# Feed-forward stage of a decoder layer: another order of the steps on each engine

## The chip, the cores and the metric

The kernel runs on one core of a Trainium2 chip. The metric is device time in microseconds (us), from the first to the last instruction of the core and the little that lies around it; lower is better. Engines are called as in the profile: PE (TensorE), DVE (VectorE), ACT (ScalarE), POOL (GpSimd) and SP, which only issues transfers here.

## What is computed

One decoder layer on 2048 tokens of width 512 (32 sequences of 64): self-attention, cross-attention, feed-forward, each behind a layer norm and with a residual add. Only the feed-forward stage is touched:

```python
Wg, Wu, Wd = dequant(gate_q, gate_s), dequant(up_q, up_s), dequant(down_q, down_s)   # int4 values, a scale per 128 inputs
gate_score = silu(einsum('bsh,ih->bsi', x, Wg))            # x: layer norm of the residual, H = 512, I = 1792
intermediate = gate_score * einsum('bsh,ih->bsi', x, Wu)
return einsum('bsi,hi->bsh', intermediate, Wd)             # added to the residual
```

## The kernel before

`feed_forward` (line 1429) cuts the tokens into 4 groups of 512 (GROUPS; a group is 4 tiles of 128 tokens) and the 1792 hidden features into R = 14 blocks of 128. A **unit** u is one block for one group: 56 units, u = 14 * group + block.

Operands are kept at near float32 precision by splitting them into a high and a low part of a faster matmul type (fp32r): x into xt_h, xt_l; the hidden tile into h_h, h_l; the down weight into wd_h, wd_l. For each unit:

- "gate": 4 products of 128 inputs each (k = 0 to 3), 2 matmuls per product (L1568, L1569), each into a PSUM bank of its own out of a ring of 4. A bank is read with its scale: ACT reads products 0 and 2 into two accumulators (L1598), DVE reads 1 and 3 and adds them on (L1653). POOL adds the two accumulators (L1644, the gate sum). ACT applies silu in place (L1631).
- "up": the same with the other weight; POOL's add is the up sum.
- "hidden": DVE multiplies silu(gate) by up (L1681), ACT copies the product to h_h (L1625), DVE subtracts to get h_l (L1685).
- "y": 4 tiles of 3 matmuls (L105 to L107) that add the unit's share to four PSUM banks over 14 units; then DVE adds the banks to the residual (L1696) and SP stores it.

So PE has 28 matmuls of 512 columns in each unit. The weights arrive as int32. While group 0 runs, a "w" step converts those of one block: ACT casts the gate weight (L1611), POOL the up weight (L1639), DVE multiplies the down weight with its scales (L1672), ACT copies it to wd_h (L1613), DVE subtracts to get wd_l (L1674). SP loads three blocks ahead (L1528 to L1539): the loads of block r are issued when gate cast, up cast and wd_h of block r - 3 are done, and the scales of r when L1672 of r - 2 is done.

Layer norm works on tiles: "ln" is the normalisation on DVE (L1663), "lnT" four PE transposes (L1555), ACT's copy to xt_h (L1607) and DVE's subtraction to xt_l (L1667). The four tiles of group 0 come in a prologue; those of the next group are done in units 6 to 9 of a group ("ln units": u = 6 to 9, 20 to 23, 34 to 37).

Every engine runs through the same hand-written list `steps` (L1470 to L1487) in order, picks the kinds that concern it, and waits on semaphores. So the order of an engine's instructions is the order of the list and, within one kind, of that engine's branch. Before, step u has gate(u), hidden(u - 1), first half of y(u - 2), up(u), second half of y(u - 2), w(u + 2), lnT. Within "hidden", DVE has the product, the read of product 3 of the next gate, then h_l. Within "up", ACT has:

```python
evict(kind, n, 0)
act.wait_ge(s_sum.sem, s_sum.at(0, 2 * n))
nc.scalar.activation(halves(n, 0)[0], halves(n, 0)[0], ACT.Silu).then_inc(s_sg.sem, 1)
evict(kind, n, 2)
```

Of the kernel before, what the change touches and what calls it, by code (L numbers as in the profile page):

```python
# [20 lines left out]
GROUP = 4  # L21
# [1407 lines left out]
def feed_forward(nc, at, io, out, m):  # L1429
# [4 lines left out]
    R = FR_TILES  # L1434
    UNITS = GROUPS * R
# [12 lines left out]
    with ExitStack() as ctx:  # L1448
# [17 lines left out]
        rstd = m["ffn_rstd"]  # L1466
        block = ctx.enter_context(nc.Block())

        LN_AT = (6, 7, 8, 9)
        steps = [("rstd", 0)] + [x for n in range(GROUP) for x in (("ln", n), ("lnT", n))]  # L1470
        steps += [("w", 0), ("w", 1)]
        for u in range(UNITS + 2):
            tg, r = divmod(u, R)
            ln = [tg * 4 + 4 + LN_AT.index(r)] if r in LN_AT and tg + 1 < GROUPS else []
            if u < UNITS:
                steps += [("ln", t) for t in ln] + [("gate", u)]
            if 1 <= u <= UNITS:
                steps.append(("hidden", u - 1))
            if u >= 2:
                steps += [("y", 2 * (u - 2))]  # L1480
            if u < UNITS:
                steps += [("up", u)]
            if u >= 2:
                steps += [("y", 2 * (u - 2) + 1)]
            if u + 2 < R:
                steps.append(("w", u + 2))
            steps += [("lnT", t) for t in ln]  # L1487

        ring = []
        for kind, n in steps:  # L1490
# [5 lines left out]
        def bank(*use):  # L1496
            return psG[ring.index(use) % 4]
# [12 lines left out]
        def halves(u, side):  # L1510
            o = (u % 2 * 4 + 2 * side) * GT
            return acc[:, o:o + GT], acc[:, o + GT:o + 2 * GT]
# [5 lines left out]
        def scale(r, side, k):  # L1518
            c = (r * 2 + side) * KT + k
            return gu_s[:, c:c + 1]  # L1520
# [72 lines left out]
        @block.scalar  # L1593
        def _(act):
            def evict(kind, n, k):
                side = kind == "up"
                act.wait_ge(s_P.sem, s_P.at(0, n * 8 + 4 * side + k))
                nc.scalar.activation(halves(n, side)[k // 2], bank(kind, n, k)[:, :], ACT.Copy, scale=scale(n % R, side, k)  # L1598
                                     ).then_inc(s_a.sem, 1)

            act.wait_ge(gu_s_in.sem, gu_s_in.at(0, 0))
            for kind, n in steps:
                if kind == "rstd":
                    rstd.scalar(act)
                if kind == "lnT":
                    act.wait_ge(s_xp.sem, s_xp.at(0, n))
                    nc.scalar.activation(tile_half(xt_h, n), bank(kind, n)[:, :].rearrange("p (k t) -> p k t", k=KT),  # L1607
                                         ACT.Copy).then_inc(s_xh.sem, 1)
                if kind == "w":
                    act.wait_ge(g_in[n % LOADS].sem, g_in[n % LOADS].at(0, n // LOADS))  # L1610
                    nc.scalar.activation(wt(wg, n), wt(wg_i, n), ACT.Copy).then_inc(s_wg.sem, 1)  # L1611
                    act.wait_ge(s_w32.sem, s_w32.at(0, n))
                    nc.scalar.activation(wt(wd_h, n), wt(wd_f, n), ACT.Copy).then_inc(s_wh.sem, 1)  # L1613
                if kind == "gate":
                    if n >= 2:
                        act.wait_ge(s_sg.sem, s_sg.at(0, n - 2))
                        act.wait_ge(s_hf.sem, s_hf.at(0, n - 2))
                    evict(kind, n, 0)
                    evict(kind, n, 2)
                if kind == "hidden":  # L1620
                    act.wait_ge(s_hf.sem, s_hf.at(0, n))
                    if n >= 3:
                        read, event = used(n - 3)
                        act.wait_ge(read.sem, read.at(0, event))
                    nc.scalar.activation(hid(h_h, n), halves(n, 1)[0], ACT.Copy).then_inc(s_hh.sem, 1)  # L1625
                if kind == "up":
                    if n >= 2:
                        act.wait_ge(s_hl.sem, s_hl.at(0, n - 2))
                    evict(kind, n, 0)
                    act.wait_ge(s_sum.sem, s_sum.at(0, 2 * n))  # L1630
                    nc.scalar.activation(halves(n, 0)[0], halves(n, 0)[0], ACT.Silu).then_inc(s_sg.sem, 1)  # L1631
                    evict(kind, n, 2)

        @block.gpsimd
        def _(pool):
            for kind, n in steps:
                if kind == "w":
                    pool.wait_ge(u_in[n % LOADS].sem, u_in[n % LOADS].at(0, n // LOADS))
                    nc.gpsimd.tensor_copy(wt(wu, n), wt(wu_i, n)).then_inc(s_wu.sem, 1)  # L1639
                if kind in ("gate", "up"):  # L1640
                    side = kind == "up"
                    a, b = halves(n, side)
                    pool.wait_ge(s_d.sem, s_d.at(0, n * 4 + 2 * side + 1))
                    nc.gpsimd.tensor_tensor(a, a, b, ALU.add).then_inc(s_sum.sem, 1)  # L1644

        @block.vector
        def _(v):
            def evict(kind, n, k):
                side = kind == "up"
                v.wait_ge(s_P.sem, s_P.at(0, n * 8 + 4 * side + k))  # L1650
                v.wait_ge(s_a.sem, s_a.at(0, n * 4 + 2 * side + k // 2))
                half = halves(n, side)[k // 2]
                nc.vector.scalar_tensor_tensor(half, bank(kind, n, k)[:, :], scale(n % R, side, k), half, ALU.mult, ALU.add  # L1653
                                               ).then_inc(s_d.sem, 1)

            v.wait_ge(gu_s_in.sem, gu_s_in.at(0, 0))
            for kind, n in steps:
                if kind == "rstd":
                    rstd.vector(v)
                if kind == "ln":  # L1660
                    if n >= 2:
                        v.wait_ge(s_xp.sem, s_xp.at(0, n - 2))
                    nc.vector.tensor_scalar(xn[:, (n % 2) * D:(n % 2 + 1) * D], xr(n), m["mv"][:, 2 * n:2 * n + 1], m["rstd"][:, n:n + 1],  # L1663
                                            ALU.subtract, ALU.mult).then_inc(s_xn.sem, 1)
                if kind == "lnT":
                    v.wait_ge(s_xh.sem, s_xh.at(0, n))
                    nc.vector.tensor_tensor(tile_half(xt_l, n), bank(kind, n)[:, :].rearrange("p (k t) -> p k t", k=KT),  # L1667
                                            tile_half(xt_h, n).bitcast(F32), ALU.subtract).then_inc(s_xl.sem, 1)
                if kind == "w":
                    v.wait_ge(d_in[n % LOADS].sem, d_in[n % LOADS].at(0, n // LOADS))  # L1670
                    v.wait_ge(ds_in[n % 2].sem, ds_in[n % 2].at(0, n // 2))
                    nc.vector.tensor_tensor(wt(wd_f, n), wt(wd_i, n), wt(s_st, n % 2), ALU.mult).then_inc(s_w32.sem, 1)  # L1672
                    v.wait_ge(s_wh.sem, s_wh.at(0, n))
                    nc.vector.tensor_tensor(wt(wd_l, n), wt(wd_f, n), wt(wd_h, n).bitcast(F32), ALU.subtract).then_inc(s_wl.sem, 1)  # L1674
                if kind == "gate":
                    evict(kind, n, 1)
                if kind == "hidden":
                    a = halves(n, 1)[0]
                    v.wait_ge(s_sum.sem, s_sum.at(0, 2 * n + 1))
                    v.wait_ge(s_sg.sem, s_sg.at(0, n))  # L1680
                    nc.vector.tensor_tensor(a, a, halves(n, 0)[0], ALU.mult).then_inc(s_hf.sem, 1)  # L1681
                    if n + 1 < UNITS:
                        evict("gate", n + 1, 3)
                    v.wait_ge(s_hh.sem, s_hh.at(0, n))
                    nc.vector.tensor_tensor(hid(h_l, n), a, hid(h_h, n).bitcast(F32), ALU.subtract).then_inc(s_hl.sem, 1)  # L1685
                if kind == "gate" and n == 0:
                    evict(kind, n, 3)
                if kind == "up":
                    evict(kind, n, 1)
                    evict(kind, n, 3)  # L1690
                if kind == "y" and (n // 2) % R == R - 1:
                    u, half = divmod(n, 2)
                    for t in range(2 * half, 2 * half + 2):
                        y = u // R * 4 + t
                        v.wait_ge(s_Y.sem, s_Y.at(0, y))
                        nc.vector.tensor_tensor(xr(y), psY[t][:, :], xr(y), ALU.add).then_inc(s_xr.sem, 1)  # L1696
# [59 lines left out]
```

## Time and profile before

| | us |
|---|---|
| median of 3 runs (lowest to highest) | 2191.48 (2189.67 to 2194.64) |
| the profiled execution | 2195.95 |
| its span, first to last instruction | 2194.2 |
| the feed-forward stage in it (1758.3 to 2194.2 on the span's clock) | 435.9 |
| mean granted TensorE clock, share of full speed | 0.922 |

Times of single rows are microseconds from the span's start. In a timeline row the first number is the start, the second the recorded duration, then engine, line, operation, output<-inputs, shape and count (x2: two such instructions merged); in square brackets the idle time of that engine just before, and what ended it. Records of matmuls overlap: PE is pipelined, so distances between starts are what counts there. An engine often starts its next instruction a little before the recorded end of the last one.

### The profile page before, as it was taken

What the parts mean: (1) busy time and instruction counts of PE and PEld (TensorE: products, weight loads), DVE (VectorE), ACT (ScalarE), POOL (GpSimd) and SP (SyncE); (2) the same over time, 40 slices, a digit from 0 to 9 for tenths busy, and PEclk for the clock granted to TensorE, in tenths of its full rate; (3) what the DMA queues carried; (4) which work ended last, traced back from release to release, by engine and by line L of the source; (5) the groups of instructions that cost most, each with busy time, mean ns of one, the idle gap of its engine ahead of it and who ended that gap; (6) DMA issues with size and microseconds to landing.
All of it is one profiled execution on the core that took longest, in us unless ns stands there. A gap on an engine that the chain in (4) does not pass through costs nothing. (4 is left out here: it accounts for less than half of the span.)

```text
span 2194.2 us, 34736 instructions
## 1 busy us (share of the span) xinstructions
PE 1860.2 (85%) x12064; PEld 1443.2 (66%) x12064; DVE 1554.7 (71%) x2450; ACT 1016.5 (46%) x1805; POOL 694.4 (32%) x628
## 2 busy tenths in 40 slices
PE   3767676776899879999999999999999868999998
PEld 2555565655777657777777777677776645777776
DVE  6697888885544467777777777777778757676665
ACT  2555464643544343444444444434344245555554
POOL 0544343431111112222322222322222234444443
PEclk8878687876899879999999999999999989999999
DMA  6000000000532310111101110201010043000000
GB/s 195 1 2 1 2 1 2 1 1 7 167 105 105 106 44 25 39 38 38 38 29 38 38 38 14 62 10 53 24 38 20 1 153 117 20 1 20 1 19 20
DMA packets 76469, 89.71 MB, mean 41 GB/s; under 512 B 9936, under 2 KB 47952, under 8 KB 76240
## 3 DMA queue, kind: packets, MB, share of 16 engines
q1 hardware_dynamic: 71376, 86.85, 12.3%
q10 hardware_dynamic: 4992, 1.49, 0.3%
q8 instruction: 66, 1.08, 0.2%
q14 instruction: 35, 0.29, 0.0%
HBM read 67.34 MB, written 20.97 MB: 40 GB/s over the span
## 5 line engine op out<-in xcount | busy, mean ns | idle before, releaser
L1337 POOL TENSOR_TENSOR swx<-swx,sinx 128x512 f32<-128x512 f32 x128 | 170.9, 1335 | 361.5 <-ACT swx L1293 361.5
L1644 POOL TENSOR_TENSOR acc_f<-acc_f 128x512 f32<-128x512 f32 x112 | 177.5, 1585 | 227.0 <-DVE acc_f L1653 227.0
L105 PE MATMUL psX<-wo_h,ot_h 128*128 128x512 f32 x512 | 209.0, 408 | 37.7 <-DVE x_res L1413 37.7
L1653 DVE SCALAR_TENSOR_TENSOR acc_f<-psF,gu_s,acc_f 128x512 f32<-128x512 f32 x224 | 166.4, 747 | 97.9 <-ACT acc_f L1598 86.9
L105 PE MATMUL psX<-xtx_h,wq_h 128*128 128x512 f32 x512 | 215.1, 420 | 3.9 <-issue 3.9
L107 PE MATMUL psX<-xtx_h,wq_l 128*128 128x512 f32 x512 | 202.4, 395 | 0.0
L106 PE MATMUL psX<-xtx_l,wq_h 128*128 128x512 f32 x512 | 201.6, 394 | 0.0
L107 PE MATMUL psX<-wo_h,ot_l 128*128 128x512 f32 x512 | 199.9, 391 | 0.0
L106 PE MATMUL psX<-wo_l,ot_h 128*128 128x512 f32 x512 | 199.7, 390 | 0.0
L1301 ACT ACTIVATE q_h<-t1x 128x512 f16<-128x512 f32 x128 | 80.8, 631 | 238.4 <-DVE t1x L1369 238.4
L1346 POOL TENSOR_TENSOR pr_x<-pr_x,mx_x 128x512 f32<-128x512 f32 x64 | 66.7, 1043 | 356.7 <-DVE mx_x L1388 356.7
L1306 ACT ACTIVATE pr_x<-pr_x 128x512 f32<-128x512 f32 x64 | 40.4, 631 | 258.6 <-POOL pr_x L1346 258.6
L1598 ACT ACTIVATE acc_f<-psF,gu_s 128x512 f32<-128x512 f32 x224 | 150.9, 682 | 19.6 <-PE psF L1569 15.1
L698 DVE TENSOR_SCALAR qm_h<-qa_h,small 128x256 f16<-128x256 f16 x256 | 152.7, 711 | 0.0
L1375 DVE TENSOR_TENSOR q_l<-t1x,q_h 128x512 f16<-128x512 f32 x128 | 88.6, 692 | 89.2 <-ACT q_h L1301 89.2
L105 PEld LDWEIGHTS psX<-wo_h,ot_h 128*128 128x128 f32 x512 | 96.1, 188 | 77.7 <-DVE ot_l L1407 37.0
L1363 DVE TENSOR_TENSOR t1x<-psX,cosx 128x512 f32<-128x512 f32 x128 | 88.2, 689 | 82.3 <-ACT swx L1293 82.3
L1369 DVE TENSOR_TENSOR t1x<-t1x,swx 128x512 f32<-128x512 f32 x128 | 136.9, 1070 | 0.0
L653 POOL TENSOR_TENSOR pr_a<-pr_a,mx_a 128x512 f32<-128x512 f32 x64 | 66.7, 1043 | 202.8 <-DVE mx_a L710 202.8
L105 PEld LDWEIGHTS psX<-xtx_h,wq_h 128*128 128x128 f32 x512 | 97.6, 191 | 30.8 <-issue 11.9
L1413 DVE TENSOR_TENSOR x_res<-psX,x_res 128x512 f32<-128x512 f32 x128 | 87.6, 685 | 40.8 <-PE psX L107 40.8
L107 PEld LDWEIGHTS psX<-xtx_h,wq_l 128*128 128x128 f32 x512 | 97.2, 190 | 22.8
(199 smaller groups left out, 5270.9 us busy)
## 6 DMA issues: line engine op xcount, KB each, us to landing
v_scratch<-v_out SPq DMA_DIRECT2D x32, 256.0 KB, 2.2
k_scratch<-k_out SPq DMA_DIRECT2D x32, 256.0 KB, 2.4
stage_x<-in_wq SPq DMA_DIRECT2D x32, 256.0 KB, 2.8
k_x<-k_scratch SPq DMA_DIRECT2D x32, 256.0 KB, 3.4
v_x<-v_scratch SPq DMA_DIRECT2D x32, 256.0 KB, 3.5
stage_x<-in_wo SPq DMA_DIRECT2D x32, 256.0 KB, 3.1
x_res<-in_x SPq DMA_DIRECT2D x4, 1024.0 KB, 14.0
ctx_in<-in_ctx SPq DMA_DIRECT2D x16, 256.0 KB, 4.0
```

The source lines that it names most:

```text
L105: nc.tensor.matmul(out, wh, xh, start=first, stop=False)
L106: nc.tensor.matmul(out, wh, xl, start=False, stop=False)
L107: return nc.tensor.matmul(out, wl, xh, start=False, stop=last)
L698: mask_heads(lambda dst, src, h: nc.vector.tensor_scalar(dst, src, h, None, ALU.mult), "qa_h", qm_h, n).then_inc(s_qmh.sem, 1)
L1337: nc.gpsimd.tensor_tensor(sw[:, o:o + GT], sw[:, o:o + GT], sinx[:, c:c + GT], ALU.mult).then_inc(s_t2.sem, 1)
L1363: nc.vector.tensor_tensor(t1[:, o:o + GT], psQ[n % 2][:, :], cosx[:, c:c + GT], ALU.mult).then_inc(s_t1.sem, 1)
L1369: nc.vector.tensor_tensor(t1[:, o:o + GT], t1[:, o:o + GT], sw[:, o:o + GT], ALU.add).then_inc(s_r.sem, 1)
L1375: nc.vector.tensor_tensor(lo, t1[:, o:o + GT].rearrange("p (c q) -> p c q", q=S), hi, ALU.subtract).then_inc(s_rl.sem, 1)
L1413: nc.vector.tensor_tensor(xr(y), psY[n % 2][:, :], xr(y), ALU.add).then_inc(s_xr.sem, 1)
L1598: nc.scalar.activation(halves(n, side)[k // 2], bank(kind, n, k)[:, :], ACT.Copy, scale=scale(n % R, side, k)).then_inc(s_a.sem, 1)
L1644: nc.gpsimd.tensor_tensor(a, a, b, ALU.add).then_inc(s_sum.sem, 1)
L1653: nc.vector.scalar_tensor_tensor(half, bank(kind, n, k)[:, :], scale(n % R, side, k), half, ALU.mult, ALU.add).then_inc(s_d.sem, 1)
```

## The change

Only the list of steps and the kinds that the engines pick change; no operation is added or dropped.

- Prologue: the normalisations run one tile ahead of the transposes; the first gate and up casts ("gu_w" 0 and 1) are put between them; the down weight of blocks 0 and 1 is no longer converted there.
- The step "w" is split: "gu_w" (gate and up cast) stays two blocks ahead; "down_w" (L1672) and "down_lo" (wd_h, wd_l) of block u come in step u itself, down_w ahead of up(u), down_lo at its end.
- ACT reads both of its up products (0, 2) before it waits for the gate sum and applies silu.
- lnT stands right behind up(u), ahead of the weight steps.
- The residual adds of the first two tiles of a group move to the end of their step, those of the last two into the next step, behind gate.

```diff
--- before.py
+++ after.py
@@ -1467,24 +1467,31 @@
         block = ctx.enter_context(nc.Block())
 
         LN_AT = (6, 7, 8, 9)
-        steps = [("rstd", 0)] + [x for n in range(GROUP) for x in (("ln", n), ("lnT", n))]
-        steps += [("w", 0), ("w", 1)]
-        for u in range(UNITS + 2):
+        steps = [("rstd", 0), ("ln", 0), ("ln", 1), ("lnT", 0), ("ln", 2), ("gu_w", 0), ("lnT", 1), ("ln", 3), ("lnT", 2), ("lnT", 3),
+                 ("gu_w", 1)]
+        for u in range(UNITS + 3):
             tg, r = divmod(u, R)
             ln = [tg * 4 + 4 + LN_AT.index(r)] if r in LN_AT and tg + 1 < GROUPS else []
             if u < UNITS:
                 steps += [("ln", t) for t in ln] + [("gate", u)]
+            if u >= 3 and (u - 3) % R == R - 1:
+                steps.append(("add", 2 * (u - 3) + 1))
             if 1 <= u <= UNITS:
                 steps.append(("hidden", u - 1))
-            if u >= 2:
+            if 2 <= u < UNITS + 2:
                 steps += [("y", 2 * (u - 2))]
+            if u < R:
+                steps.append(("down_w", u))
             if u < UNITS:
-                steps += [("up", u)]
-            if u >= 2:
+                steps += [("up", u)] + [("lnT", t) for t in ln]
+            if u + 2 < R:
+                steps.append(("gu_w", u + 2))
+            if u < R:
+                steps.append(("down_lo", u))
+            if 2 <= u < UNITS + 2:
                 steps += [("y", 2 * (u - 2) + 1)]
-            if u + 2 < R:
-                steps.append(("w", u + 2))
-            steps += [("lnT", t) for t in ln]
+            if 2 <= u < UNITS + 2 and (u - 2) % R == R - 1:
+                steps.append(("add", 2 * (u - 2)))
 
         ring = []
         for kind, n in steps:
@@ -1606,9 +1613,10 @@
                     act.wait_ge(s_xp.sem, s_xp.at(0, n))
                     nc.scalar.activation(tile_half(xt_h, n), bank(kind, n)[:, :].rearrange("p (k t) -> p k t", k=KT),
                                          ACT.Copy).then_inc(s_xh.sem, 1)
-                if kind == "w":
+                if kind == "gu_w":
                     act.wait_ge(g_in[n % LOADS].sem, g_in[n % LOADS].at(0, n // LOADS))
                     nc.scalar.activation(wt(wg, n), wt(wg_i, n), ACT.Copy).then_inc(s_wg.sem, 1)
+                if kind == "down_lo":
                     act.wait_ge(s_w32.sem, s_w32.at(0, n))
                     nc.scalar.activation(wt(wd_h, n), wt(wd_f, n), ACT.Copy).then_inc(s_wh.sem, 1)
                 if kind == "gate":
@@ -1627,14 +1635,14 @@
                     if n >= 2:
                         act.wait_ge(s_hl.sem, s_hl.at(0, n - 2))
                     evict(kind, n, 0)
+                    evict(kind, n, 2)
                     act.wait_ge(s_sum.sem, s_sum.at(0, 2 * n))
                     nc.scalar.activation(halves(n, 0)[0], halves(n, 0)[0], ACT.Silu).then_inc(s_sg.sem, 1)
-                    evict(kind, n, 2)
 
         @block.gpsimd
         def _(pool):
             for kind, n in steps:
-                if kind == "w":
+                if kind == "gu_w":
                     pool.wait_ge(u_in[n % LOADS].sem, u_in[n % LOADS].at(0, n // LOADS))
                     nc.gpsimd.tensor_copy(wt(wu, n), wt(wu_i, n)).then_inc(s_wu.sem, 1)
                 if kind in ("gate", "up"):
@@ -1666,10 +1674,11 @@
                     v.wait_ge(s_xh.sem, s_xh.at(0, n))
                     nc.vector.tensor_tensor(tile_half(xt_l, n), bank(kind, n)[:, :].rearrange("p (k t) -> p k t", k=KT),
                                             tile_half(xt_h, n).bitcast(F32), ALU.subtract).then_inc(s_xl.sem, 1)
-                if kind == "w":
+                if kind == "down_w":
                     v.wait_ge(d_in[n % LOADS].sem, d_in[n % LOADS].at(0, n // LOADS))
                     v.wait_ge(ds_in[n % 2].sem, ds_in[n % 2].at(0, n // 2))
                     nc.vector.tensor_tensor(wt(wd_f, n), wt(wd_i, n), wt(s_st, n % 2), ALU.mult).then_inc(s_w32.sem, 1)
+                if kind == "down_lo":
                     v.wait_ge(s_wh.sem, s_wh.at(0, n))
                     nc.vector.tensor_tensor(wt(wd_l, n), wt(wd_f, n), wt(wd_h, n).bitcast(F32), ALU.subtract).then_inc(s_wl.sem, 1)
                 if kind == "gate":
@@ -1688,7 +1697,7 @@
                 if kind == "up":
                     evict(kind, n, 1)
                     evict(kind, n, 3)
-                if kind == "y" and (n // 2) % R == R - 1:
+                if kind == "add":
                     u, half = divmod(n, 2)
                     for t in range(2 * half, 2 * half + 2):
                         y = u // R * 4 + t
```

## Rows read from the trace of the kernel before

**Rows 1.** Busy time per engine (instructions), granted clock, DMA share, GB/s; one stretch, windows view.
```profile
1940.00:2000.00 60.00, 59.30 (x254) 44.90 (x252) 41.86 (x59) 34.44 (x56) 25.99 (x17) 1.00 0.00 1
```

**Rows 2.** Timeline of DVE, ACT and POOL, steps 17 and 18, rows of one loop.
```profile
1913.95 1.29 POOL L1644 TENSOR_TENSOR acc_f<-acc_f 128x512 f32<-128x512 f32 x1 [2.17 <-DVE acc_f L1653]
...
1915.28 0.69 DVE L1681 TENSOR_TENSOR acc_f<-acc_f 128x512 f32<-128x512 f32 x1 [0.75 <-POOL acc_f L1644]
...
1915.89 0.74 DVE L1653 SCALAR_TENSOR_TENSOR acc_f<-psF,gu_s,acc_f 128x512 f32<-128x512 f32 x1
...
1916.67 0.69 DVE L1685 TENSOR_TENSOR h_l<-acc_f,h_h 128x512 fp32r<-128x512 f32 x1
1916.72 1.80 POOL L1644 TENSOR_TENSOR acc_f<-acc_f 128x512 f32<-128x512 f32 x1 [1.47 <-DVE acc_f L1653]
...
1918.55 0.63 ACT L1631 ACTIVATE acc_f<-acc_f 128x512 f32<-128x512 f32 x1 [1.26 <-POOL acc_f L1644]
...
1919.09 1.40 ACT L1598 ACTIVATE acc_f<-psF,gu_s 128x512 f32<-128x512 f32 x2
...
1920.69 1.29 POOL L1644 TENSOR_TENSOR acc_f<-acc_f 128x512 f32<-128x512 f32 x1 [2.17 <-DVE acc_f L1653]
```

**Rows 3.** Timeline of PE: first and 21st of a run of matmuls without a wait.
```profile
1914.50 0.39 PE L105 MATMUL psF<-wdf_h,h_h 128*128 128x512 f32 x1
...
1919.06 0.39 PE L1568 MATMUL psF<-xtf_h,wg 128*128 128x512 f32 x1
```

**Rows 4.** Timeline of DVE, ACT and POOL, group 0, steps 2 and 3, one loop.
```profile
1799.27 0.68 DVE L1672 TENSOR_TENSOR wdf_full<-wdf_int,s_stage 128x512 f32<-128x512 int32 x1
...
1799.44 1.67 POOL L1644 TENSOR_TENSOR acc_f<-acc_f 128x512 f32<-128x512 f32 x1 [2.17 <-DVE acc_f L1653]
...
1799.99 0.63 ACT L1613 ACTIVATE wdf_h<-wdf_full 128x512 fp32r<-128x512 f32 x1 [0.96 <-DVE wdf_full L1672]
...
1800.65 1.00 DVE L1674 TENSOR_TENSOR wdf_l<-wdf_full,wdf_h 128x512 fp32r<-128x512 f32 x1 [0.70 <-ACT wdf_h L1613]
...
1801.05 1.08 POOL L1639 CAST wu<-wu_int 128x512 fp32r<-128x512 int32 x1
...
1801.58 0.74 DVE L1653 SCALAR_TENSOR_TENSOR acc_f<-psF,gu_s,acc_f 128x512 f32<-128x512 f32 x1
...
1803.66 1.80 POOL L1644 TENSOR_TENSOR acc_f<-acc_f 128x512 f32<-128x512 f32 x1 [1.53 <-DVE acc_f L1653]
...
1805.49 0.63 ACT L1631 ACTIVATE acc_f<-acc_f 128x512 f32<-128x512 f32 x1 [1.33 <-POOL acc_f L1644]
...
1806.03 0.67 ACT L1598 ACTIVATE acc_f<-psF,gu_s 128x512 f32<-128x512 f32 x1
...
1807.47 0.68 DVE L1672 TENSOR_TENSOR wdf_full<-wdf_int,s_stage 128x512 f32<-128x512 int32 x1
```

**Rows 5.** Timeline of the prologue: first tile, second normalisation, first gate matmul.
```profile
1762.19 0.55 DVE L1663 TENSOR_SCALAR xn_f<-x_res,mv,rstd 128x512 f32<-128x512 f32 x1
...
1762.79 1.12 PE L1555 MATMUL psF<-ident,xn_f 128*128 128x128 f32 x4 [6.44 <-DVE xn_f L1663]
...
1763.94 0.60 ACT L1607 ACTIVATE xtf_h<-psF 128x512 fp32r<-128x512 f32 x1 [2.08 <-PE psF L1555]
...
1765.18 0.54 DVE L1663 TENSOR_SCALAR xn_f<-x_res,mv,rstd 128x512 f32<-128x512 f32 x1
...
1774.31 0.76 PE L1568 MATMUL psF<-xtf_h,wg 128*128 128x512 f32 x1 [1.46 <-ACT wg L1611]
```

**Rows 6.** Timeline: DVE's last up read in two ln units of group 1; one tile's transposes.
```profile
1940.28 0.75 DVE L1653 SCALAR_TENSOR_TENSOR acc_f<-psF,gu_s,acc_f 128x512 f32<-128x512 f32 x1 [1.78 <-ACT acc_f L1598]
...
1947.82 0.75 DVE L1653 SCALAR_TENSOR_TENSOR acc_f<-psF,gu_s,acc_f 128x512 f32<-128x512 f32 x1 [1.78 <-ACT acc_f L1598]
...
2059.17 0.60 PE L1555 MATMUL psF<-ident,xn_f 128*128 128x128 f32 x4
```

**Rows 7.** Loads of the gate weight (14, 256 KB each), from the view of that tile.
```profile
DMA to landing us min/median/max: 2.5/2.9/5.7
```

## The prediction

> **What bounds the kernel now.** The chain of waits and the windows view came first: the feed-forward stage, 435.9 us, is the only one touched, and late in it PE is busy 59.3 of 60 us at a granted clock of 1.00, which is the 2.4 GHz level [rows 1]. That looks like a PE bound and is not quite one: records of matmuls overlap, so I took distances between starts. 20 matmuls without a wait took 1919.06 - 1914.50 = 4.56 us, 0.228 each [rows 3]; a unit's 28 need 28 x 0.228 = 6.38 us. The timeline shows a period of 6.74: up sum to up sum, 1913.95 to 1920.69 [rows 2].
>
> The same rows show what makes 6.74, a loop through three engines: up sum (POOL) to product 1.33, product to read of gate product 3 0.61, that read to gate sum 0.83, gate sum to silu 1.83, silu to read of up product 2 0.54, that to the next up sum 1.60 (ACT's read, then DVE's). The sum is 6.74. PE is 0.36 us per unit short of being the bound, and silu lies in the loop only because ACT's read of up product 2 stands behind it.
>
> While group 0 runs, the loop is longer: from L1672 to L1672, 1799.27 to 1807.47, 8.20 us [rows 4]. Its steps are L1672 to wd_h 0.72, wd_h to wd_l 0.66, wd_l to the read of gate product 1 0.93, that to the gate sum 2.08, gate sum to silu 1.83, silu to the up read 0.54, that to L1672 1.44. So DVE waits for ACT in the middle of its list, and everything lies in a row. The prologue is a row too: from one normalisation to the next 1765.18 - 1762.19 = 2.99 us, four times, and the first gate matmul starts at 1774.31 [rows 5].
>
> **The change, part by part.** No operation goes or comes; only waits do.
>
> *Prologue.* Tile 2 can now be normalised where tile 1 was (1765.18: DVE does it behind the subtraction of tile 0), and tile 3's transposes follow tile 2's. Normalisation 0.60, two sets of transposes 2 x 1.13, copy and subtraction some 0.65 each [rows 5]: 1765.18 + 0.60 + 2.26 + 1.30 = 1769.3, about 0.2 for the handover: 1769.5. **Gain 4.8** (4 to 5.5). The casts put between the tiles lie on ACT and POOL, which idle there.
>
> *First units.* Before, ACT does the conversions of blocks 0 and 1 ahead of the first gate read; now two wd_h passes of 0.63 [rows 4] and their waits for DVE lie behind unit 0's reads. **Gain 1.5** (0 to 3).
>
> *Weight conversion split, units 0 to 11.* In the new order DVE's L1672 stands ahead of its up reads and ACT's silu and gate cast lie between the gate sum and wd_h. The loop that is left, started at the read of gate product 1: to the gate sum 2.08, the gate sum, silu 0.54, gate cast 0.54 (an ACT pass of the same shape), wd_h to wd_l 0.66, wd_l to the next read 0.93. The gate sum is the unknown. It hands on after 1.83 with one DVE operation on two SBUF inputs beside it (h_l at 1916.67) and lasts 1.29 without [rows 2], so one such operation costs it 0.5. Now L1672 comes right behind h_l and is another: 2.33. Sum 2.08 + 2.33 + 0.54 + 0.54 + 0.66 + 0.93 = 7.08 us, taken as 7.1 against 8.20; **gain 12 x 1.1 = 13.1**. Ends: 6.6 if L1672 does not hold up POOL (gain 19), 7.6 if the product must also wait out the up cast, which now starts as the up sum ends (0.6; gain 7). I take 7.1, the value that the sums at 1.80 and 1.29 give. The four ln units of group 0 have ACT's copy and the normalisation in the new loop as in the old one: no difference counted, -2 to +2 in the bounds.
>
> This split moves waits of SP too. The loads of block r wait for wd_h of r - 3, which comes about two steps later than before, and ACT wants the gate weight one step later. The loop is wd_h 0.66, issue and landing 2.9 (at most 5.7) [rows 7], gate cast 0.54: 4.1, at most 6.9, both under 7.1. No cost, as long as loads land within 5.9. Units 12 and 13, which now do down conversions that were done earlier, count as nothing (0.6 either way).
>
> *Silu behind both up reads, units 14 to 55.* The 0.54 of silu leaves the loop at once. Up product 2 is read when PE has it, the up sum is then early, and the longest loop left is POOL's own: product to gate read 0.61, to gate sum 0.83, gate sum 1.83, up sum up to 1.83, 5.1 in all, under 6.38. So PE ends last, at 6.38. Silu is late next, by nothing: the product that wants it also wants the up sum, which POOL does behind the gate sum. 34 ordinary units give 34 x 0.36 = 12.1. The 8 ln units: 7.54 from one to the next, 1940.28 to 1947.82 [rows 6], is 0.80 over an ordinary unit. I count that for 6 of the 8, since the first of a group overlaps with what was early. PE still has four transposes there, 0.60 as recorded and some 0.4 without the overlap. 8 x 0.36 + 6 x 0.80 - 8 x 0.4 = 4.4. **Gain 16.5** (11 if each ordinary unit keeps 0.15 of stall, 18 at best). lnT ahead of the weight steps and the moved adds go together: PE does the transposes where it did nothing else, and the adds wait for banks that are done; an add of two tiles ahead of a product can hold PE up by some 0.3, three times, as one in front of the up reads did before. Counted as nothing.
>
> *End.* Unit 55's up read no longer waits for silu, and with PE as the bound its whole chain starts closer to its matmuls: between 0.54 and 4, **gain 2**; then the chain from its up sum to the end is as before.
>
> Sum 4.8 + 1.5 + 13.1 + 16.5 + 2 = 37.9 us. The profiled execution took 2195.95, 4.5 above the median of 2191.48; it gives 2158.1 on its own scale, and on the median's **2153.6**.
>
> **A rule to weigh.** Rows first: wd_l at 1800.65 lasted 1.00, ending 0.5 after the up sum (1799.44 + 1.67), and the cast behind it took 1.08 [rows 4]. The Trainium skill, "SBUF — State Buffer", section "SBUF: two separate sides", says that GpSimd and a VectorE operation with two SBUF inputs take a shared pair of ports as an exclusive lock, held for a whole instruction, and that the loser blocks fully. The rows agree. By that rule the product would also wait out the up cast; that is the 7.6 above, worked out from the cast's row, and the rival below.
>
> **The rivals.**
> - *POOL and DVE hold each other up in full.* The product of a unit starts as the up cast does and loses some 0.5 in units 0 to 11: 7.6 per unit, 6 us given back, **2159.5**. For: wd_l's 1.00. Against: DVE may be first.
> - *PE is not reached.* After silu another wait holds the period near 6.74 in units 14 to 55, for instance ACT or DVE blocked in order on a late read. Then 12 of the 16.5 are lost: **2165.7**. Against: ACT and DVE are busy 34.4 and 41.9 of 60 us [rows 1] and no other loop that I find comes over 5.1.
> - *No hold-up on POOL.* 6.6 per unit: **2147.5**.
> - *Slower: late loads.* Place: ACT's gate cast in group 0, behind a load issued only after wd_h three blocks earlier; with ACT stand silu's successors and the next gate reads. Period = 1.2 + landing. The other parts gain 24.8, so 12 units must lose 2.1 each, period 10.3, landing 9.1 or more. At a landing of 11: 12.2 per unit, 48 lost, **2215**. Against: 2.9 as median, 5.7 at most, and fewer loads at once than in the prologue.
> - *It does nothing* is excluded for silu: both the wait and the read are in the loop's rows.
>
> **How the numbers follow.** Forecast 0.62, full hold-up 0.18, PE not reached 0.10, no hold-up 0.06, late loads or another stall 0.04. Worst ends of the terms: 4 + 0 + 5 + 11 + 0.5 = 20.5 (2171); best 5.5 + 3 + 21 + 18 + 4 = 51.5 (2140). All worst together is unlikely; the range runs from 2141 to 2167, which takes in the first four cases. A measurement of this kernel can tell about 0.2%, 4.4 us, from no change. All cases but the last lie well beyond that: faster 0.95, within it 0.02, slower 0.03.
>
> **What would show it.** Right: the first gate matmul some 5 us earlier against the stage's start; up sum to up sum 6.4 in late units, with POOL's idle rows no longer the chain; the gate sum near 2.3 and a period near 7.1 in group 0; hardly any wait of PE on banks. Wrong: casts of ACT released by a load, a product with a long record beside a cast, PE's distances above 0.228 in late units, or a granted clock below 1.00 there.

## The result and the profile after

The changed kernel takes **2153.76 us** (median; 2153.2 to 2155.72) against 2190.78 (2189.67 to 2194.64) beside it: ratio **0.9829**, interval 0.9813 to 0.9844. The forecast was 2153.6 with a range of 2141 to 2167. Its total was right; the experiments show that the way to it was wrong in one large term.

The profiled execution took 2153.38; its span is 2151.6. The stages ahead of the feed-forward, which nobody touched, ended 4.4 us earlier in it than in the profile of before. So that this does not count, I measure the **stage** from the start of the reciprocal of rstd to the end of the span, in each profile. Before it starts at 1761.90:

```profile
1761.90 0.25 DVE L1003 RECIPROCAL rstd<-rstd 128x16 f32<-128x16 f32 x1 [1.62 <-ACT rstd L1008]
```

and lasts 2194.2 - 1761.90 = 432.3. After, in the timeline of DVE and PE at the same place:

```profile
1757.52 0.25 DVE L1003 RECIPROCAL rstd<-rstd 128x16 f32<-128x16 f32 x1 [1.62 <-ACT rstd L1008]
...
1757.81 1.00 DVE L1671 TENSOR_SCALAR xn_f<-x_res,mv,rstd 128x512 f32<-128x512 f32 x2
...
1765.02 0.77 PE L1575 MATMUL psF<-xtf_h,wg 128*128 128x512 f32 x1 [1.46 <-ACT wg L1618]
```

The stage is 2151.6 - 1757.52 = 394.1, 38.2 less. Two normalisations now stand together, and the first gate matmul comes 7.5 after the reciprocal; it came 12.4 after it [rows 5]. The lines behind the list of steps have numbers 7 to 9 higher than before.

**Late units.** The windows view of the stretch of [rows 1] (length; busy time of PE, its weight loads, DVE, ACT, POOL; granted clock; DMA), then the timeline of all engines over one unit of group 1 and the ln unit behind it:

```profile
1940.00:2000.00 60.00, 59.91 (x264) 49.30 (x263) 42.09 (x62) 38.00 (x57) 29.44 (x19) 1.00 0.05 18
```

```profile
1904.67 0.68 DVE L1690 TENSOR_TENSOR acc_f<-acc_f 128x512 f32<-128x512 f32 x1
...
1905.65 0.39 PE L1575 MATMUL psF<-xtf_h,wu 128*128 128x512 f32 x1
...
1907.21 0.69 ACT L1605 ACTIVATE acc_f<-psF,gu_s 128x512 f32<-128x512 f32 x1 [0.16 <-PE psF L1576]
...
1907.94 0.63 ACT L1640 ACTIVATE acc_f<-acc_f 128x512 f32<-128x512 f32 x1
...
1911.02 0.68 DVE L1690 TENSOR_TENSOR acc_f<-acc_f 128x512 f32<-128x512 f32 x1
...
1912.00 0.39 PE L1575 MATMUL psF<-xtf_h,wu 128*128 128x512 f32 x1
...
1917.85 0.68 DVE L1690 TENSOR_TENSOR acc_f<-acc_f 128x512 f32<-128x512 f32 x1
```

ACT's read of up product 2 is released by PE and no longer stands behind silu, which waits for POOL; silu comes after it, and the product comes every 1911.02 - 1904.67 = 6.35, where it was 6.74 [rows 2]. From one first up matmul to the next is 6.35 as well: 28 matmuls without a gap. The unit with four transposes takes 6.83, before 7.55. PE is the bound.

**Group 0.** The timeline of DVE, ACT and POOL, one unit, answers to [rows 4]:

```profile
1782.18 0.62 POOL L1647 CAST wu<-wu_int 128x512 fp32r<-128x512 int32 x1
...
1782.28 1.07 DVE L1690 TENSOR_TENSOR acc_f<-acc_f 128x512 f32<-128x512 f32 x1 [0.54 <-POOL acc_f L1652]
...
1784.05 0.69 DVE L1694 TENSOR_TENSOR h_l<-acc_f,h_h 128x512 fp32r<-128x512 f32 x1
...
1784.09 1.79 POOL L1652 TENSOR_TENSOR acc_f<-acc_f 128x512 f32<-128x512 f32 x1 [1.29 <-DVE acc_f L1661]
...
1784.66 1.78 DVE L1680 TENSOR_TENSOR wdf_full<-wdf_int,s_stage 128x512 f32<-128x512 int32 x1
...
1786.36 1.40 DVE L1661 SCALAR_TENSOR_TENSOR acc_f<-psF,gu_s,acc_f 128x512 f32<-128x512 f32 x2
...
1787.68 0.68 DVE L1683 TENSOR_TENSOR wdf_l<-wdf_full,wdf_h 128x512 fp32r<-128x512 f32 x1
...
1787.83 1.68 POOL L1652 TENSOR_TENSOR acc_f<-acc_f 128x512 f32<-128x512 f32 x1 [1.95 <-DVE acc_f L1661]
...
1788.28 0.74 DVE L1661 SCALAR_TENSOR_TENSOR acc_f<-psF,gu_s,acc_f 128x512 f32<-128x512 f32 x1
...
1789.55 1.07 DVE L1690 TENSOR_TENSOR acc_f<-acc_f 128x512 f32<-128x512 f32 x1 [0.53 <-POOL acc_f L1652]
```

The period is 1789.55 - 1782.28 = 7.27, close to the forecast's 7.1, but made of other things. The multiplication L1680 stands right behind h_l, meets POOL's gate sum (1784.09 to 1785.88) and ends at 1786.44: 1.78 in place of the 0.68 that it takes alone [rows 4]. All that DVE has behind it is late by that: up reads, wd_l, the up sum, the product; and the product then meets the up cast and takes 1.07. Nothing in this loop waits for ACT. L1680 lasts 1.77 or 1.78 in 13 of the 14 units, all but the first; its group by line and shape (nanoseconds, min/median/max):

```profile
L1680 DVE TENSOR_TENSOR wdf_full<-wdf_int,s_stage x14: 683/1778/1784, 1769.5 to 1868.2; 128x512 f32<-128x512 int32 x14
```

Loads are not in the way. The view of the gate weight's tile answers to [rows 7]:

```profile
DMA to landing us min/median/max: 2.5/3.1/6.5
```

The 6.5 is a load issued in the prologue, at 1758.35; those issued from unit 0 on land within 3.4.

Where the 38.2 went, by the start of the product of unit 0, 13 and 55, each against the reciprocal:

| | before | after | gain | forecast |
|---|---|---|---|---|
| to the product of unit 0 | 23.97 | 17.88 | 6.1 | 4.8 + 1.5 |
| unit 0 to 13 | 108.85 | 97.66 | 11.2 | 13.1 |
| unit 13 to 55 | 289.57 | 270.23 | 19.3 | 16.5 |
| unit 55 to the end | 9.91 | 8.31 | 1.6 | 2 |

The third row takes in the last distance, from product 54 to product 55, which falls from 6.74 to 5.48: 0.9 more than a plain unit gains. The forecast counted that in its "End".

### The profile page after: what moved, and what is told of

The parts are those of the page before. It is cut to its first block and busy times, and to the rows that moved or that the text cites. A ratio compares the mean times of both kernels' runs of the same rounds, so it can differ in the third digit from the quotient of the medians.

```text
span 2151.6 us, 34736 instructions
## 1 busy us (share of the span) xinstructions
PE 1835.0 (85%) x12064; PEld 1445.6 (67%) x12064; DVE 1567.2 (73%) x2450; ACT 1024.6 (48%) x1805; POOL 690.4 (32%) x628
## 3 DMA queue, kind: packets, MB, share of 16 engines
q8 instruction: 66, 1.08, 0.2%
```

## The experiments

The same comparison, the stage and the usual period of a plain unit in group 0, for every kernel of the study. Each ratio is to the kernel before on the same chip.

| kernel | median us | ratio (interval) | stage | group 0 |
|---|---|---|---|---|
| before | 2190.78 | 1 | 432.3 | 8.2 |
| the whole change | 2153.76 | 0.9829 (0.9813 to 0.9844) | 394.1 | 7.27 |
| 1 silu's place alone | 2155.58 | 0.9839 (0.9821 to 0.9856) | 393.2 | 6.32 |
| 2 all but silu | 2184.33 | 0.9966 (0.9956 to 0.9977) | 425.0 | 7.81 |
| 3 old prologue | 2159.87 | 0.9857 (0.9836 to 0.9879) | 400.0 | 7.27 |
| 4 L1680 behind up and lnT | 2149.46 | 0.98 (0.9779 to 0.9821) | 386.9 | 6.32 |
| 5 L1680 behind up, ahead of lnT | 2147.24 | 0.9793 (0.9772 to 0.9814) | 383.1 | 6.32 |
| 6 up cast between the sums | 2152.03 | 0.9813 (0.979 to 0.9836) | 390.9 | 6.89 |
| 7 conversion not split | 2149.69 | 0.9807 (0.9786 to 0.9827) | 387.4 | 6.32 |
| 8 lnT at the end | 2154.42 | 0.9829 (0.9808 to 0.985) | 394.2 | 7.27 |
| 9 old adds | 2156.54 | 0.9844 (0.9828 to 0.986) | 392.9 | 7.27 |
| 10 as 5, with old adds | 2142.46 | 0.9769 (0.9755 to 0.9782) | 381.7 | 6.32 |
| 11 as 10, down_lo ahead of the casts | 2141.67 | 0.9774 (0.976 to 0.9788) | 382.5 | 6.57 |

The stage is read in one profile of each kernel. Units 13 to 55, which 3, 4, 5 and 6 leave as they are in the whole change, last 270.1 to 270.2 in all of them (270.23 in the whole change), so I take parts of 1 us as shown; the times show 4 or more.

**1. Silu's place alone.** Only this of the change, in the kernel before:

```diff
                     evict(kind, n, 0)
+                    evict(kind, n, 2)
                     act.wait_ge(s_sum.sem, s_sum.at(0, 2 * n))
                     nc.scalar.activation(halves(n, 0)[0], halves(n, 0)[0], ACT.Silu).then_inc(s_sg.sem, 1)
-                    evict(kind, n, 2)
```

> The kernel before with one edit: ACT reads both up products before it waits for the gate sum and applies silu. Theory (loops): late units go from 6.74 to 6.35 us, as with the whole change, and the end gains too, 21 us together; and since the wait also leaves the loop of group 0, whose rest then adds up to 6.6 to 7.0 us with the conversions where they were, group 0 gains at least as much as with the whole change. In all about 32 us: 2156 to 2162. Rival (the weight split is what shortens group 0): group 0 stays near 8.2 us a unit, 21 us in all: 2168 to 2172.

2155.58, just under its span: the whole gain of the change, though prologue and conversion are those of before. Group 0 shows why. The timeline of DVE, ACT and POOL, one unit:

```profile
1788.98 0.68 DVE L1681 TENSOR_TENSOR acc_f<-acc_f 128x512 f32<-128x512 f32 x1
...
1790.36 0.69 DVE L1685 TENSOR_TENSOR h_l<-acc_f,h_h 128x512 fp32r<-128x512 f32 x1
1790.40 1.80 POOL L1644 TENSOR_TENSOR acc_f<-acc_f 128x512 f32<-128x512 f32 x1 [1.53 <-DVE acc_f L1653]
...
1791.00 1.41 DVE L1653 SCALAR_TENSOR_TENSOR acc_f<-psF,gu_s,acc_f 128x512 f32<-128x512 f32 x2
...
1792.24 0.64 ACT L1632 ACTIVATE acc_f<-acc_f 128x512 f32<-128x512 f32 x1 [0.70 <-POOL acc_f L1644]
1792.33 0.68 DVE L1672 TENSOR_TENSOR wdf_full<-wdf_int,s_stage 128x512 f32<-128x512 int32 x1
...
1793.95 0.77 DVE L1674 TENSOR_TENSOR wdf_l<-wdf_full,wdf_h 128x512 fp32r<-128x512 f32 x1 [0.94 <-ACT wdf_h L1613]
...
1795.30 0.67 DVE L1681 TENSOR_TENSOR acc_f<-acc_f 128x512 f32<-128x512 f32 x1
```

DVE's up reads now run beside POOL's gate sum and hold it up by nothing more (1.80, as before with h_l alone), and L1672 comes when that sum is over. The period is 1795.30 - 1788.98 = 6.32. 28 matmuls in 6.32 are 0.226 each, and in the windows view PE is busy without a gap:

```profile
1785.00:1805.00 20.00, 20.00 (x85) 16.37 (x84) 17.09 (x27) 14.37 (x26) 14.39 (x10) 0.94 0.47 155
```

The old loop of [rows 4] went from the gate sum through silu to the up read and on to L1672. Taken out of it, silu opens that loop too; the split was not needed for it.

**2. All but silu.** The reverse: the changed kernel with silu between the two reads.

> The whole change, but silu again between ACT's two up reads. Theory: late units return to 6.74 us (+17) and the end to its old length (+3); the prologue stays 5 us shorter; group 0 is near 7.6 to 8.2 us a unit, since silu is again ahead of the up sum. In all 2177 to 2185. Rival (silu's place is worth little where the other parts are there): 2160 or less.

2184.33, 7.3 of the stage. It lies in the span that was expected, at its upper end, and late units stay at 6.74. The 7.3 is 5.5 by the product of unit 0 and 5.4 from unit 0 to 13 (7.81 a plain unit for 8.20), less 3.6 behind, where one distance at each of the three group boundaries is 8.29 in place of 7.10. So with silu in its old place the split does shorten group 0, by 0.4 a unit; it is beside silu's new place that it loses (7).

**3. The old prologue.** In the changed kernel:

```diff
-        steps = [("rstd", 0), ("ln", 0), ("ln", 1), ("lnT", 0), ("ln", 2), ("gu_w", 0), ("lnT", 1), ("ln", 3), ("lnT", 2), ("lnT", 3),
-                 ("gu_w", 1)]
+        steps = [("rstd", 0)] + [x for n in range(GROUP) for x in (("ln", n), ("lnT", n))]
+        steps += [("gu_w", 0), ("gu_w", 1)]
```

> The whole change, but the prologue tile by tile as before, with the first two gate and up casts behind it. Theory: the first gate matmul comes 5 us later and all behind it too: 2157 to 2160. Rival (the first loads or the loop of the first units hide it): within 2 us of the whole change, 2153 to 2156.

The stage is 6.0 longer, within the expected time. The first gate matmul is back at 12.41 behind the reciprocal. But the down conversions of blocks 0 and 1 still come in units 0 and 1 here, as in the whole change, so the 6.0 is the prologue's order alone, forecast at 4.8. The product of unit 0 comes 23.56 behind the reciprocal, where it was 23.97: that leaves 0.4 for the forecast's "first units", 1.5. In 7, with the new order and these conversions ahead of unit 0, it comes at 18.38 for 17.88, which is the same 0.5.

**4 and 5. The multiplication moved.** In 4 `("down_w", u)` goes behind up(u) and lnT; in 5 between the two:

```diff
-            if u < R:
-                steps.append(("down_w", u))
             if u < UNITS:
-                steps += [("up", u)] + [("lnT", t) for t in ln]
+                steps += [("up", u)]
+            if u < R:
+                steps.append(("down_w", u))
+            steps += [("lnT", t) for t in ln]
```

> The whole change, but the multiplication of the down weight with its scales (L1680) moved from in front of DVE's up reads to behind them, so that it no longer meets POOL's gate sum. Theory (in the changed kernel DVE and POOL shut each other out: L1680 lasts 1.8 instead of 0.7 us beside the gate sum, and what stands behind it on DVE is late): L1680 falls to 0.7, units of group 0 from 7.27 to 6.4 to 6.8 us, 5 to 9 us in all: 2145 to 2149. Rival (group 0 is set by the path gate sum, silu, casts on ACT, wd_l, as forecast): 7.0 to 7.3 us a unit, 2152 to 2156.

Stage 386.9, 7.2 less, and 6.32 in group 0, a little better than the 6.4 to 6.8 expected: the place ahead of the up reads was the cost. The median of 2149.46 is 0.5 over its span. What is left are the ln units at 8.33. The timeline of DVE and ACT in one of them, for 4:

```profile
1824.46 0.69 DVE L1675 TENSOR_TENSOR xtf_l<-psF,xtf_h 128x512 fp32r<-128x512 f32 x1 [0.97 <-ACT xtf_h L1614]
1825.07 0.89 DVE L1680 TENSOR_TENSOR wdf_full<-wdf_int,s_stage 128x512 f32<-128x512 int32 x1
...
1826.00 0.63 ACT L1621 ACTIVATE wdf_h<-wdf_full 128x512 fp32r<-128x512 f32 x1 [1.05 <-DVE wdf_full L1680]
...
1826.66 0.69 DVE L1683 TENSOR_TENSOR wdf_l<-wdf_full,wdf_h 128x512 fp32r<-128x512 f32 x1 [0.70 <-ACT wdf_h L1621]
```

DVE waits for ACT's copy, and then ACT for DVE. Version 5 puts the multiplication into the 0.97.

> The whole change with the down weight's multiplication behind the two up reads and still ahead of lnT. Theory (in the run with it behind up and lnT, stage 386.9, the ln units of group 0 last 8.33 because DVE idles 0.97 ahead of lnT's subtraction while ACT copies, and the multiplication behind it then makes wd_h wait 1.05): the multiplication fits into that idle time, wd_l starts about 1.0 earlier in each of the four ln units, these last some 7.3, and the stage is about 383 (382 to 384.5), the time about 2145. Rival (the multiplication now meets POOL's gate sum, or another wait takes over at once): ln units stay at 8 or more, stage 386 or more.

```profile
1823.72 0.68 DVE L1681 TENSOR_TENSOR wdf_full<-wdf_int,s_stage 128x512 f32<-128x512 int32 x1
1824.77 0.69 DVE L1676 TENSOR_TENSOR xtf_l<-psF,xtf_h 128x512 fp32r<-128x512 f32 x1 [0.37 <-ACT xtf_h L1615]
1825.81 0.85 DVE L1684 TENSOR_TENSOR wdf_l<-wdf_full,wdf_h 128x512 fp32r<-128x512 f32 x1 [0.35 <-ACT wdf_h L1622]
```

DVE's rows again, for 5: the ln units take 7.33 and the stage is 383.1, both as the theory said; the time is 2147.24 where about 2145 was expected, a difference too small for these times.

**6. The cast out of the product's way.** POOL casts the up weight behind the gate sum:

```diff
-                if kind == "gu_w":
+                w = n if kind == "gu_w" and n < 2 else n + 2 if kind == "down_w" and n + 2 < R else None
+                if w is not None:
```

> The whole change with POOL's up cast moved from behind the up sum to between the gate sum and the up sum, so that it no longer runs beside DVE's product. Theory (the two engines exclude each other for whole operations; the product lost 0.4 to the cast and the multiplication 1.1 to the gate sum): the product is back at 0.68, the multiplication stays at 1.78 and the cast starts behind it; the loop of group 0 falls from 7.27 to 6.9, stage 389 to 390.5, time about 2149. Rival A (the cast follows the gate sum at once and the multiplication waits for both): multiplication 2.3 or more, loop 7.5 or more, stage 396 or more, time 2156 or more. Rival B (the product was not held by the cast): loop stays 7.27, time as the whole change, 2153.8.

The timeline of POOL and DVE, one unit:

```profile
1784.33 0.69 DVE L1691 TENSOR_TENSOR acc_f<-acc_f 128x512 f32<-128x512 f32 x1 [0.53 <-POOL acc_f L1653]
...
1785.76 1.79 POOL L1653 TENSOR_TENSOR acc_f<-acc_f 128x512 f32<-128x512 f32 x1 [1.47 <-DVE acc_f L1662]
...
1786.33 1.78 DVE L1681 TENSOR_TENSOR wdf_full<-wdf_int,s_stage 128x512 f32<-128x512 int32 x1
...
1787.49 1.08 POOL L1648 CAST wu<-wu_int 128x512 fp32r<-128x512 int32 x1
...
1791.21 0.69 DVE L1691 TENSOR_TENSOR acc_f<-acc_f 128x512 f32<-128x512 f32 x1 [0.52 <-POOL acc_f L1653]
```

The product is back at 0.69, the multiplication still takes 1.78, and now the cast takes 1.08 behind it. The loop falls to 6.88. Rivals A and B are out; the stage misses its span by 0.4, and the time, 2152.03, lies 3 above the 2149 expected.

**7. Not split.** The conversion of both kinds two blocks ahead, blocks 0 and 1 at the end of the new prologue:

```diff
+        steps += [("down_w", 0), ("down_lo", 0), ("down_w", 1), ("down_lo", 1)]
...
-            if u < R:
-                steps.append(("down_w", u))
...
-                steps.append(("gu_w", u + 2))
-            if u < R:
-                steps.append(("down_lo", u))
+                steps += [("gu_w", u + 2), ("down_w", u + 2), ("down_lo", u + 2)]
```

> The whole change, but with the down weight converted two blocks ahead at the end of the step, directly behind the gate and up cast, as before; blocks 0 and 1 at the end of the new prologue. Theory (the split gains nothing; the multiplication in front of the up reads is what it costs): group 0 runs at 6.3 as it did with silu's place alone, stage 386 to 390, time 2146 to 2150, under the whole change. Rival (the forecast's view, the split is what shortens group 0): period back near 8, stage 402 or more, time 2161 or more.

Stage 387.4. The split with its place ahead of the up reads **costs 6.7**; the forecast had it gain 13.1. The split alone costs nothing: with the multiplication behind the up reads (4) the stage is 386.9. It is the place that costs.

**8. lnT at the end of the step:**

```diff
-                steps += [("up", u)] + [("lnT", t) for t in ln]
+                steps += [("up", u)]
...
+            steps += [("lnT", t) for t in ln]
```

> The whole change, but with lnT at the end of its step as before. Theory (in groups 1 and 2 the five units around lnT took 33.67 with the new place and 34.88 with the old one): 1.2 lost in each of the two groups, group 0 open by 2 either way, stage 396.5 (394.5 to 398.5), time 2156. Rival (lnT's place is worth nothing, as the forecast counted it): stage 394.1, time 2153.8.

The stage is the same within 0.2, which is the rival's number, but not because nothing happens. Groups 1 and 2 lose 2.5, as the theory said; in group 0 the ln units fall from 8.33 to 7.70 and give it back. The total alone would have been read as the rival.

**9. The adds where they were:**

```diff
-            if u >= 3 and (u - 3) % R == R - 1:
-                steps.append(("add", 2 * (u - 3) + 1))
...
                 steps += [("y", 2 * (u - 2))]
+                if (u - 2) % R == R - 1:
+                    steps.append(("add", 2 * (u - 2)))
...
-                steps.append(("add", 2 * (u - 2)))
+                steps.append(("add", 2 * (u - 2) + 1))
```

> The whole change with the residual adds where they were before (ahead of the up reads and at the end of the step). Theory (at a group boundary the adds now stand ahead of the product: two products take 7.54 + 5.54 = 13.08, where the run with silu's place alone has 12.70): 0.4 less at each of three boundaries, stage 392.9 (392.5 to 393.4), time within 2 of the whole change's 2153.8. Rival (the new place of the adds helps, elsewhere than at the product): stage 395 or more.

The stage is 392.9 and the product keeps 6.35 across the boundary. The moved adds cost 1.2; the median of 2156.54 (2152.86 to 2159.78) cannot tell that: it lies 2.8 above the whole change's where 2 at most was expected, and its interval overlaps the whole change's.

**10 and 11. The best of it.** 10 is the edits of 5 and 9 together. 11 adds to it:

```diff
+            if u < R:
+                steps.append(("down_lo", u))
             if u + 2 < R:
                 steps.append(("gu_w", u + 2))
-            if u < R:
-                steps.append(("down_lo", u))
```

> The version with the down weight's multiplication between up and lnT, and the residual adds where they were before. Theory: 1.1 under the 383.1 of that version, stage 382.0, time about 2145 to 2146, some 8 under the whole change. Rival (the boundary's 0.4 is only a late product that the next one makes up): stage 383.1.

Stage 381.7, 1.4 under that of 5, and 2142.46, some 11 us under the whole change: the fastest kernel of the study beside 11, from which the times do not tell it.

> The same as the run before it, and wd_h and wd_l ahead of the gate and up cast of two blocks on. Theory (in the ln units of group 0, 7.33 each, DVE waits 0.35 for wd_h behind the gate cast, and wd_l then lasts 0.85 beside POOL's up cast): wd_l starts about 0.4 earlier, 1.5 to 2 in four units, stage 380 to 380.5, time about 2144. Rival A (wd_l now waits out POOL's up sum instead): no gain, stage 382. Rival B (the up cast, which stays behind POOL's up sum, is what ends the row): no gain either, product above 0.9.

No gain: the stage is 382.5, the time no different from 10. The ln units fall to 7.07, and the plain units rise to 6.57. The timeline of DVE and ACT in a plain unit shows why:

```profile
1793.27 0.68 DVE L1681 TENSOR_TENSOR wdf_full<-wdf_int,s_stage 128x512 f32<-128x512 int32 x1
...
1793.99 0.63 ACT L1622 ACTIVATE wdf_h<-wdf_full 128x512 fp32r<-128x512 f32 x1 [0.17 <-DVE wdf_full L1681]
...
1794.65 1.00 DVE L1684 TENSOR_TENSOR wdf_l<-wdf_full,wdf_h 128x512 fp32r<-128x512 f32 x1 [0.70 <-ACT wdf_h L1622]
...
1795.82 0.75 DVE L1662 SCALAR_TENSOR_TENSOR acc_f<-psF,gu_s,acc_f 128x512 f32<-128x512 f32 x1 [0.16 <-ACT acc_f L1606]
```

wd_l starts earlier, but then it meets POOL's up sum (1793.43 to 1795.10), as rival A had it, and ends 2.38 behind the start of L1681, the same as in 10. ACT now waits for L1681 and casts the gate weight after wd_h, so its first read of the next gate starts 1.77 behind L1681 (1.48 in 10), and DVE waits for it: 2.55 from L1681 to its own gate read, 2.31 in 10. That is the 0.25 by which the period grew.

## Why the prediction was right, and where it was not

- **Prologue and first units: right in sum.** 6.3 forecast, 6.1 to the first product. The prologue's order has nearly all of it (6.0 in 3, 4.9 of it at the first gate matmul, for 4.8); the two conversions put behind unit 0 have 0.4 or 0.5, for 1.5.
- **Weight conversion split: the step that failed.** It read the loop of group 0 off [rows 4], with silu as one of its links, and then credited the opening of that loop to the split; silu's removal was priced for units 14 to 55 only. Silu's place alone takes group 0 from 8.2 to 6.32 (1), 19.7 from unit 0 to 13 by the same measure as in the table. That left the split nothing to gain in plain units, where PE is the bound at 6.32, and with its place ahead of the up reads it costs 6.7 (7). What the forecast took from the split came from silu. (12 x 1.1 is also 13.2, not 13.1; nothing hangs on it.)
- **The gate sum at 2.33 in that step: wrong, too.** The forecast let two DVE operations in a row hold POOL up. POOL's sum stayed at 1.79: h_l held it up once, then POOL had its turn, and L1680 was the one to wait. So DVE lost 1.1, and the loop went through DVE and POOL instead of ACT's casts. That 7.27 came out beside 7.1 is chance. The rival without a hold-up on POOL had its condition met, but not its 6.6, since DVE paid instead.
- **The rule that was weighed: right, in more places than it was used.** The product waited out the up cast, 1.07 for 0.69, as the rival of full hold-up had it, and 6 gives that back when the cast goes elsewhere; a long product beside a cast was among the forecast's own signs of being wrong. The Trainium skill ("SBUF — State Buffer", section "SBUF: two separate sides") says that whichever of the two starts first has the shared ports for the whole instruction. The trace agrees: L1680 ends 0.56 behind POOL's sum (1785.88 and 1786.44), the product 0.55 behind the cast (1782.80 and 1783.35). The forecast used the rule for POOL as the loser and, in a rival, for the product, and not for L1680, the one instruction that the change moves next to a POOL sum.
- **Silu in late units: right.** A plain unit gains 0.39 (6.74 to 6.35, where 6.38 was taken from 20 distances), 13.1 in 34 units for 12.1. The ln units stood at 6.97, 7.55, 7.54 and 7.53 in group 1 and stand at 6.83 four times: with the 6.71 behind them, which falls too, 4.5 in both groups for 4.4. The other 1.7 of the table's 19.3 is not theirs: 0.9 is the last distance, 0.5 the first (5.84, behind a late product 13), 0.4 one unit that took 7.10 before. The rival that PE is not reached is out.
- **Silu's part in the ln units: smaller than the forecast had it.** With silu's place alone (1) units 13 to 55 gain 17.6, but the eight ln units only 2.1 of it. The rest of the 4.5 comes with lnT's place, which the forecast counted as nothing.
- **lnT and adds at nothing: right in sum.** 0.2 and -1.2, the first out of 2.5 gained in groups 1 and 2 and 2.3 lost in group 0, the second 0.4 at each of three boundaries, where the forecast named 0.3 and left it out.
- **End: 2.4 for 2, in part for another reason.** 0.9 is the last distance, as forecast. The other 1.6 lies behind product 55, where the chain was to be as before; it is PE's clock (below).
- **Late loads: out.** From unit 0 on loads land within 3.4, under the 5.9 that the forecast set as the limit, and no gate cast of ACT is released by a load.

Two errors cancelled: group 0's gain was silu's, and at 19.7 larger than the 13.1 put down to the split, and the split's cost of 6.7 was not seen; 19.7 - 6.7 is 13.0. So the right total is luck. Silu alone 39.1, the prologue 6.0, the split -6.7, lnT 0.2, the adds -1.2: 37.4 of the 38.2. The rest can be how they meet, or the spread between profiles.

## What to carry to other kernels

When a wait leaves a loop, price it in every stretch whose loop has that wait as a link, before anything else in that stretch is credited. Before an operation is moved, look up what runs on the engine that shares its ports at the new place, and ask of both who is already waiting. A sum that comes out right proves none of its terms: undo or do each edit alone.

## What the runs showed that was not expected

**DVE and POOL take turns.** The timeline of DVE and POOL in an ln unit of the changed kernel:

```profile
1825.66 1.30 POOL L1652 TENSOR_TENSOR acc_f<-acc_f 128x512 f32<-128x512 f32 x1 [1.95 <-DVE acc_f L1661]
...
1826.10 1.41 DVE L1683 TENSOR_TENSOR wdf_l<-wdf_full,wdf_h 128x512 fp32r<-128x512 f32 x1
...
1826.90 1.07 POOL L1647 CAST wu<-wu_int 128x512 fp32r<-128x512 int32 x1
...
1827.43 0.83 DVE L1671 TENSOR_SCALAR xn_f<-x_res,mv,rstd 128x512 f32<-128x512 f32 x1
```

POOL's sum is undisturbed and ends at 1826.96; the subtraction ends 0.55 later, the cast 0.46 after that, the normalisation 0.29 after that. Each waits for the one that was there, and an engine's second operation does not overtake the other's first. The normalisation, with one large SBUF input, takes part as well (0.54 alone, [rows 5]); DVE's reads of PSUM do not: in group 0 the one at 1788.28, in the middle of POOL's up sum, takes 0.74 as [rows 2] has it.

**PE's clock at the very end.** The timeline of PE in the last twelve matmuls, and the windows view of a part of them, before:

```profile
2186.43 0.50 PE L105 MATMUL psF<-wdf_h,h_h 128*128 128x512 f32 x1 [2.23 <-DVE h_l L1685]
...
2187.36 0.63 PE L105 MATMUL psF<-wdf_h,h_h 128*128 128x512 f32 x1
...
2190.63 0.39 PE L107 MATMUL psF<-wdf_h,h_l 128*128 128x512 f32 x1
```

```profile
2187.00:2190.00 3.00, 3.00 (x9) 2.33 (x8) 1.38 (x2) 0.00 (x0) 0.00 (x0) 0.51 0.23 87
```

The same matmuls in the timeline of after:

```profile
2145.42 0.50 PE L105 MATMUL psF<-wdf_h,h_h 128*128 128x512 f32 x1 [0.59 <-DVE h_l L1694]
...
2148.05 0.39 PE L107 MATMUL psF<-wdf_h,h_l 128*128 128x512 f32 x1
```

Before, PE stood idle for 2.23 ahead of them, and among them the granted clock is 0.51, the 1.2 GHz level. After, the idle time is 0.59, and the windows view has a clock of 1.00 from 2145.40 to 2148.00. From the first start to the last it is 2190.63 - 2186.43 = 4.20 and 2148.05 - 2145.42 = 2.63: 1.57 of the 1.6 in the last row of the table. Version 2, with silu in its old place, has 2.23 and 4.22 again; the ten others have 0.58 or 0.59 ahead of these matmuls and 2.62 to 2.64 for them. So it is with silu's place that this gain comes.
